# Second LSTM of a four-layer kernel: two steps a PSUM bank, two pairs of gates in the rows of a tile

## The chip, the cores and the metric

The kernel runs on one core of one Trainium2 chip. The engines of the core work side by side and wait for one another by semaphores: PE (TensorE, matrix products), VectorE (DVE), ScalarE (ACT), GpSimd (POOL), and SyncE (SP), which issues the DMAs. The metric is the device time of one launch in microseconds.

## The reference

Four layers stand one behind the other, each adding its result to x, of shape (4, 1024, 512): a sparsifier, an LSTM, a gated linear recurrence and a second LSTM. The change is in the last of them alone:

```python
xW = jnp.einsum('ntd,dg->ntg', x, Wx) + b
c0 = jnp.zeros_like(h0)
def step(carry, xw_t):
    prev_h, prev_c = carry
    A = xw_t + prev_h @ Wh
    i = jax.nn.sigmoid(A[:, 0:Hdim])
    f = jax.nn.sigmoid(A[:, Hdim:2 * Hdim])
    o = jax.nn.sigmoid(A[:, 2 * Hdim:3 * Hdim])
    g = jnp.tanh(A[:, 3 * Hdim:4 * Hdim])
    next_c = f * prev_c + i * g
    next_h = o * jnp.tanh(next_c)
    return ((next_h, next_c), next_h)
```

There are 4 batch rows, 1024 steps and 512 hidden units, so 2048 gate values for each batch row and step. A step needs the h of the step before.

## The kernel before, in words

`program` calls `load_and_sparsify`, `lstm` (the first LSTM; the gate products of the third layer run in it too), `gated_scan`, `lstm` again with the tag `q_` for the second LSTM, and `store`. Everything stays in SBUF. Only the loop of the second LSTM matters here. The names in the rows: `q_` is the second LSTM, `q_PA` and `q_PB` are the PSUM banks of its halves A and B (two banks each), `q_H` is h as fp16 in two parts, `q_HH` h as fp32, `q_XH` the two parts of x, `q_GT` the transposed gates, `q_PREA` and `q_PREB` the summed gates, `q_GBA` and `q_GBB` activated gates with the cell state, `q_PRA` and `q_PRB` the products, `q_SIGOA` the output gate, `q_TC` the tanh of the cell state.

**Halves.** The 512 units are cut into half A (`first`) and half B (`second`), 256 units with four gates each. A half is 8 column tiles of 128 gate values (`GA`), in the order g, i, f, o, two tiles each.

**Products (`bias_product` L441, `x_product` L446, `h_product` L452).** The small operand (h or x, at most 32 columns: 4 batch rows, a high and a low fp16 part, up to 4 steps) is the one that is loaded into the array, and the weights stream past it. The array is used as four column groups of 32 (`NJ` = 4): a set of four matmuls, one for each group j, gives 32 rows of PSUM each. Over k (four pieces of 128 inputs) and two fp16 parts of the weights, a half needs 8 sets of 256 streamed columns for h, 8 for x.

**Steps a bank.** A bank holds V = 4 steps: x and bias of four steps are put into it at once, while the other bank is used; then each step adds h to its own rows, 8 rows further on. `h_product` therefore loads 8, 16, 24 or 32 columns (`rows = 2 * B * (u + 1)`), all but the last 8 of them zero.

**PE's order (`a_round` L502).** Eight steps make a pass of the loop. In each step:

```python
pe.wait_ge(s["h_a"], now)
for k, part in of_first:
    h_product(first, v, u, k, part)
for k, part in in_between:
    h_product(second, v, u, k, part)
pe.wait_ge(s["h_b"], now)
for k, part in of_second:
    last = h_product(first, v, u, k, part)
last.then_inc(s["gates_a"], 1)
```

So A's half of h comes first (4 sets for half A, then `BETWEEN` = 3 sets for half B), then, when B's half of h is there, the 4 last sets of half A, the 5 last ones of half B, and 4 sets of x for the next bank.

**VectorE's order (`a_round` L740), 17 instructions a step.** Transposition of A's gates g, i, f (192 columns) and of o (64 columns), L692; sum of the two parts of h, L697; transposition of B's g, i, f; product L700 for A; one sum for A's o with B's g, i, f; cell state L703 for A; transposition and sum of B's o; then h of A (L710 fp32, L713 high part, L718 low part, with the product of B between), cell state and h of B. Each engine runs its instructions in the order written.

**ScalarE's order (L580).** tanh of A's g, i, f; sigmoid of A's o; tanh of A's cell state; the same three for B.

**GpSimd.** Every four steps it adds four steps of h to x (L433) and cuts the next four steps of x into parts (L396, L397, L400).

Of the kernel before, what the change touches and what calls it, by code (L numbers as in the profile page):

```python
# [12 lines left out]
F32 = mybir.dt.float32  # L13
F16 = mybir.dt.float16
BF16 = mybir.dt.bfloat16
I32 = mybir.dt.int32
ALU = mybir.AluOpType
ACT = mybir.ActivationFunctionType
AX = mybir.AxisListType

B, T, D = 4, 1024, 512
P = 128
NC = D // P
Q = 32
NJ = P // Q
G4 = 4 * D
NG = 4 * NC
# [4 lines left out]
XCOLS = T * B  # L32
# [3 lines left out]
SUMS = NC * B  # L36
PREP = 6
XTAIL = 2 * UB
NF = NC // 2
# [9 lines left out]
RUNS = ((0, 3, 1), (0, 0, 3), (NF, 3, 1), (NF, 0, 3))  # L49
GA = NG // 2  # L50
USUAL = (2.0 ** -6, 1.0)
H_SCALE = 2.0 ** 7
W_TOP = 2.0 ** 13
BIG = 3.0e38


class Sems:


    def __init__(self, nc, ctx, prefix, names):  # L60
        self.h = {n: ctx.enter_context(nc.semaphore(prefix + n)) for n in names.split()}
# [5 lines left out]
def in_chip_order():  # L67

    at = 0
    for chunk, gate, n in RUNS:  # L70
        yield at, slice(gate, gate + n), slice(chunk, chunk + NF)
        at += n * NF


def load_weight(dst, src, sp, sem, chunks=range(NC)):


    v = src.rearrange("(k p) (g m) -> p k g m", p=P, g=4)
    for k in chunks:
        for at, gates, units in in_chip_order():  # L80
            n = (gates.stop - gates.start) * NF
            sp.dma_start(dst[:, k, at * P:(at + n) * P].rearrange("p (g m) -> p g m", m=NF * P),
                         v[:, k, gates, units.start * P:units.stop * P]).then_inc(sem, 16)


def load_and_sparsify(nc, m, x, cond, lstm_loads, small):


    with ExitStack() as ctx:
# [108 lines left out]
        def _(dve):  # L198
            nc.vector.memset(m.one[:], 1.0).then_inc(s["zs"], 1)
            for a in ax:  # L200
                nc.vector.memset(a[:, T:T + 1], BIG).then_inc(s["zs"], 1)
            dve.wait_ge(s["zs"], 5)
# [579 lines left out]
            dve.wait_ge(s["xadd"], 2 * ROUNDS + 2)  # L782


class Front:


# [153 lines left out]
def store(nc, m, out):  # L941

    with ExitStack() as ctx:
        s = Sems(nc, ctx, "s_", "tp cpv cps out")
        tp = [ctx.enter_context(nc.psum_tensor(f"s_tp{i}", [P, 512], F32)) for i in range(8)]
        xo = m.xa_all[:, 0:B * TB * D].rearrange("p (n d) -> p n d", d=D)
        block = ctx.enter_context(nc.Block())

        @block.tensor
        def _(pe):  # L950
            for n in range(B * TB):
                b, tb = divmod(n, TB)
                if n >= 8:
                    pe.wait_ge(s["cpv"] if n % 2 == 0 else s["cps"], (n - 8) // 2 + 1)
                for c in range(NC):
                    src = m.xb[:, c, 0:XCOLS].rearrange("p (t b) -> p b t", b=B)[:, b, tb * P:(tb + 1) * P]
                    last = nc.tensor.transpose(tp[n % 8][:, c * P:(c + 1) * P], src, m.ident[:])  # L957
                last.then_inc(s["tp"], 1)

        @block.vector  # L960
        def _(dve):
            for n in range(0, B * TB, 2):
                dve.wait_ge(s["tp"], n + 1)
                nc.vector.tensor_copy(xo[:, n, :], tp[n % 8][:]).then_inc(s["cpv"], 1)

        @block.scalar
        def _(act):
            for n in range(1, B * TB, 2):
                act.wait_ge(s["tp"], n + 1)
                nc.scalar.activation(xo[:, n, :], tp[n % 8][:], ACT.Copy).then_inc(s["cps"], 1)  # L970

        @block.sync
        def _(sp):
            for n in range(0, B * TB, 2):
                b, tb = divmod(n, TB)
                sp.wait_ge(s["cpv"], n // 2 + 1)
                sp.wait_ge(s["cps"], n // 2 + 1)
                sp.dma_start(out[b, tb * P:(tb + 2) * P, :].rearrange("(n p) d -> p n d", p=P), xo[:, n:n + 2, :]).then_inc(s["out"], 16)
            sp.wait_ge(s["out"], 16 * (B * TB // 2))
# [34 lines left out]
def program(nc, x, cond, wx1, wh1, b1, wf, bf, wi, bi, wh, bh, wx3, wh3, b3, out):  # L1014
    with ExitStack() as ctx:
        m = Memory(nc, ctx)

        weights1, weights3 = m.lstm_weights(m.xb_all), m.lstm_weights(m.xa_all)
        front = Front(nc, m, (wf, wi, wh), (bf, bi, bh))

        ahead = ((NC - 1) * XCOLS - NC * G4) // G4
        load_and_sparsify(nc, m, x, cond, [(weights1[0], wx1), (weights1[1], wh1)], front.small)
        lstm(nc, m, "p_", m.xa_all, weights1, wh1, b1, NC, front)
        gated_scan(nc, m, front, m.xb_all[:, NC * XCOLS:], weights3, wx3, wh3, ahead)
        lstm(nc, m, "q_", m.xb_all, weights3, wh3, b3, ahead)
        store(nc, m, out)


# [21 lines left out]
```

## Time and profile before

| | us |
|---|---|
| median of 3 runs | 7597.12 |
| lowest, highest | 7595.23, 7598.28 |
| the profiled execution | 7595.71 |
| its span, from the first to the last instruction | 7593.9 |

The busy shares of the span are PE 72%, loads of PE's small operand (PEld) 58%, VectorE 74%, ScalarE 30%, GpSimd 10%. They are averages over four layers; the second LSTM's loop takes the last 3.5 ms or so. In the rows further down, times are in us, those of a timeline count from the start of the span, and `x16` is the number of instructions that a row merges: its duration runs from the first one's start to the last one's end. PE's duration of one matmul contains the way through the array, so matmuls overlap and the distance of their starts tells the rate.

### The profile page before, as it was taken

To read this page: it belongs to the slowest core of one execution; us is meant where nothing else is said; L and a number is where in the kernel's file an instruction comes from. 1 tells how busy PE (TensorE), PEld (TensorE's weight loads), DVE (VectorE), ACT (ScalarE), POOL (GpSimd) and SP (SyncE) were. 2 spreads that over 40 slices of the span, in tenths; PEclk is the share of its full clock that TensorE was granted. 3 is DMA by queue.
4 is the path that set the end of the run, shared out by engine and by line. 5 is a ranking of instruction groups with operands and counts; after the bars stand their busy time and mean duration, and the time that the engine had idled before them with its cause. 6 is when DMAs were issued, how large, how long until landed. Compare 5 with 4: busy or idle time off the path is not lost. (4 is left out here: it accounts for less than half of the span.)

```text
span 7593.9 us, 410522 instructions
## 1 busy us (share of the span) xinstructions
PE 5466.1 (72%) x171584; PEld 4380.9 (58%) x171584; DVE 5604.1 (74%) x36104; ACT 2249.0 (30%) x12975; POOL 758.9 (10%) x2112
## 2 busy tenths in 40 slices
PE   1688888888888888888705777777777777767776
PEld 1566666666666666666604555555555555555555
DVE  8777777777777777777796666766666666666666
ACT  5322222322232222222343222222222222222222
POOL 4100000000000000000001000000000000000000
PEclk5999999999999999999959999999999999999999
DMA  3011111111111111111220000000000000000001
GB/s 105 11 33 34 34 34 33 33 30 34 34 34 33 34 30 34 34 34 34 81 74 1 0 0 0 0 0 0 0 0 0 0 0 0 0 0 0 0 0 44
DMA packets 263704, 167.32 MB, mean 22 GB/s; under 512 B 14192, under 2 KB 252912, under 8 KB 262640
## 3 DMA queue, kind: packets, MB, share of 16 engines
q1 hardware_dynamic: 263664, 166.82, 7.2%
q8 instruction: 21, 0.34, 0.0%
q14 instruction: 19, 0.16, 0.0%
HBM read 44.60 MB, written 24.64 MB: 9 GB/s over the span
## 5 line engine op out<-in xcount | busy, mean ns | idle before, releaser
L455 PE MATMUL q_PA<-scratch,q_H 128*8 128x256 f16 (+1 forms) x32768 | 1258.1, 274 | 1057.4 <-DVE q_H L718 1057.4
L455 PE MATMUL p_PA<-scratch,p_H 128*8 128x256 f16 (+1 forms) x32768 | 1258.5, 274 | 642.1 <-DVE p_H L718 635.6
L455 PEld LDWEIGHTS q_PA<-scratch,q_H 128*8 128x8 f16 (+1 forms) x32768 | 647.1, 90 | 1486.6 <-DVE q_H L718 1345.3
L455 PE MATMUL p_PB<-scratch,p_H 128*8 128x256 f16 (+1 forms) x32768 | 1249.9, 273 | 0.0
L455 PE MATMUL q_PB<-scratch,q_H 128*8 128x256 f16 (+1 forms) x32768 | 1249.4, 273 | 0.0
L455 PEld LDWEIGHTS p_PA<-scratch,p_H 128*8 128x8 f16 (+1 forms) x32768 | 646.4, 90 | 1027.4 <-DVE p_H L718 882.6
L692 DVE STREAM_TRANSPOSE q_GT<-q_PA 128x192 f32<-128x192 f32 (+1 forms) x2048 | 526.3, 295 | 744.8 <-PE q_PA L455 744.8
L692 DVE STREAM_TRANSPOSE p_GT<-p_PA 128x192 f32<-128x192 f32 (+1 forms) x2048 | 518.1, 291 | 494.7 <-PE p_PA L455 494.7
L455 PEld LDWEIGHTS p_PB<-scratch,p_H 128*8 128x8 f16 (+1 forms) x32768 | 833.3, 92 | 61.4
L455 PEld LDWEIGHTS q_PB<-scratch,q_H 128*8 128x8 f16 (+1 forms) x32768 | 833.4, 92 | 61.0
L584 ACT ACTIVATE q_GBA<-q_PREA 128x24 f32<-128x24 f32 x1024 | 194.7, 190 | 1896.7 <-DVE q_PREA L697 1896.7
L584 ACT ACTIVATE p_GBA<-p_PREA 128x24 f32<-128x24 f32 x1024 | 194.7, 190 | 1780.9 <-DVE p_PREA L697 1780.9
L692 DVE STREAM_TRANSPOSE p_GT<-p_PB 128x192 f32<-128x192 f32 (+1 forms) x2048 | 639.2, 312 | 0.5 <-PE p_PB L455 0.5
L692 DVE STREAM_TRANSPOSE q_GT<-q_PB 128x192 f32<-128x192 f32 (+1 forms) x2048 | 638.9, 312 | 0.0
L534 PE MATMUL p_Z<-xa,xb 128*128 x2976 | 463.8, 292 | 0.0
L534 PEld LDWEIGHTS p_Z<-xa,xb 128*128 128x128 f32 x2976 | 369.3, 190 | 104.8 <-issue 104.8
L433 POOL TENSOR_TENSOR xa<-xa,p_HH 128x64 f32 x256 | 94.2, 368 | 3147.2 <-DVE p_H L718 3147.2
L433 POOL TENSOR_TENSOR xb<-xb,q_HH 128x64 f32 x256 | 81.8, 320 | 3163.1 <-DVE q_H L718 3163.1
L697 DVE TENSOR_TENSOR p_PREA<-p_GT 128x24 f32<-128x24 f32 (+1 forms) x2048 | 369.2, 180 | 34.9
L697 DVE TENSOR_TENSOR q_PREA<-q_GT 128x24 f32<-128x24 f32 (+1 forms) x2048 | 366.8, 179 | 34.9
L718 DVE SCALAR_TENSOR_TENSOR q_H<-q_HH,q_H 128x8 f16<-128x8 f32 x2048 | 341.9, 167 | 35.4
L718 DVE SCALAR_TENSOR_TENSOR p_H<-p_HH,p_H 128x8 f16<-128x8 f32 x2048 | 341.5, 167 | 35.4
(243 smaller groups left out, 9320.3 us busy)
## 6 DMA issues: line engine op xcount, KB each, us to landing
xb<-scratch SPq DMA_DIRECT2D x372, 256.0 KB, 2.9
kept<-p_NORM SPq DMA_DIRECT2D x124, 128.0 KB, 1.9
scratch<-in_x_dram SPq DMA_DIRECT2D x8, 1024.0 KB, 5.6
out_dram<-xa SPq DMA_DIRECT2D x16, 512.0 KB, 6.1
scratch<-kept SPq DMA_DIRECT2D x4, 1984.0 KB, 7.9
xb<-kept SPq DMA_DIRECT2D x3, 1984.0 KB, 21.4
xb<-in_L_cond_Wx_dram SPq DMA_DIRECT2D x8, 384.0 KB, 5.8
xb<-in_L_cond_Wh_dram SPq DMA_DIRECT2D x8, 384.0 KB, 5.6
```

The lines of the kernel that those rows point to most:

```text
L433: nc.gpsimd.tensor_tensor(here, here, HH[:, v].rearrange("p u (c b) -> p c u b", b=B), ALU.add).then_inc(s["xadd"], 1)
L455: last = nc.tensor.matmul(half.banks[buf][Q * j:Q * j + rows, 0:GA * Q], H[:, u, k, 0:rows], w16[:, part, k, j, half_cols(half)], start=False,
L534: last = nc.tensor.matmul(Z[:, w * AB:(w + 1) * AB], front.chunk(w)[:, k, :], xt[:, k, bass.ds(block * AB - AB, AB)], start=(k == 0), stop ...
L584: nc.scalar.activation(first.tanhs, first.pre_gif.rearrange("p (n m) -> p n m", n=3), ACT.Tanh, scale=half_scale).then_inc(s["g_a"], 1)
L692: return nc.vector.transpose(GT[:, lo:hi, :].rearrange("p g n -> p (g n)"), half.banks[v][:, (lo - half.at) * Q:(hi - half.at) * Q])
L697: return nc.vector.tensor_tensor(by_unit(dst), GT[:, lo:hi, at:at + B], GT[:, lo:hi, at + B:at + 2 * B], ALU.add)
L718: return nc.vector.scalar_tensor_tensor(nxt[:, :, B:2 * B], by_unit(HH[:, v, u, half.cols]), H_SCALE, nxt[:, :, 0:B], ALU.mult, ALU.subtract)
```

## The change

The second LSTM is no longer built by `lstm` but by a new function, `lstm_pairs`. What differs:

- **Two steps a bank for four.** A tile of 32 rows now holds 2 steps (u) x 2 pairs of gates (gg) x 2 parts x 4 batch rows. The 8 column tiles of a half become two groups of four tiles (gg = 0 is g, i; gg = 1 is f, o), both put into the same 128 columns of the bank, at different rows.
- **128 streamed columns for 256.** Each product exists twice, for gg = 0 and 1, with weights of 128 columns. The operand that is loaded is always 32 columns: a window into a wider, otherwise zero array (`H` of 56 columns, `XH`, `ONES` and `CS` of 40), placed so that the parts fall on the right rows.
- **One transposition and one sum a half.** A transposition of 128 columns takes all four gates of a half, and one sum of 32 elements writes g, i, f, o side by side. The separate treatment of o is gone, and with it the waits that coupled the halves.
- **B_SETS = 4** narrow sets of half B are done between A's and B's half of h, for 3 wide ones.
- **ScalarE** takes A's sigmoid straight behind A's tanh; B's tanh now has its own wait, for B's sum.
- **Loop.** A pass has 4 steps for 8. GpSimd cuts x into parts every 2 steps, half as much at a time, and adds h to x every 4 steps, once in a pass, whose wait on VectorE stands ahead of the first h of the pass.

```diff
+STEPS = 4
+B_SETS = 4
+X_COLS = 2 * B + Q
+H_AT = 3 * 2 * B
+H_COLS = H_AT + Q
...
+def lstm_pairs(nc, m, tag, x_all, weights, wh, b, wh_there):
...
+        H = sbt("H", [P, NC, H_COLS], F16)
+        HH = sbt("HH", [P, STEPS, NC * B])
...
+        in_rows = lambda a, gg: a[..., 2 * B - 2 * B * gg:2 * B - 2 * B * gg + Q]
+        h_rows = lambda k, u, gg: H[:, k, H_AT - 4 * B * u - 2 * B * gg:H_AT - 4 * B * u - 2 * B * gg + Q]
...
+            with pool.Fori(0, T // STEPS) as r:
+                for v in range(2):
+                    pool.wait_ge(s["xw"], pool.snap(r * 2 + (v + 1)))
+                    pool.wait_ge(s["xh"], pool.snap(r * 2 + (v + 2)))
+                    parts_of_x(xt_ahead[:, :, bass.ds(r * STEPS * B + v * 2 * B, 2 * B)], v, pool.snap(r * 2 + (v + 3)))
+                ready = pool.snap(r * STEPS + (STEPS + 1))
+                pool.wait_ge(s["h_a"], ready)
+                pool.wait_ge(s["h_b"], ready)
...
+            cols = lambda half, gg: slice((half.at + gg * 4) * Q, (half.at + gg * 4 + 4) * Q)
...
+            def h_product(half, buf, u, k, part, gg):
+                for j in range(NJ):
+                    last = nc.tensor.matmul(half.banks[buf][Q * j:Q * (j + 1), 0:4 * Q], h_rows(k, u, gg),
+                                            w16[:, part, k, j, cols(half, gg)], start=False,
+                                            stop=(k == NC - 1 and part == 1 and gg == 1), skip_group_check=True)
+                return last
+
+            x_order = [(half, k, part, gg) for half in (first, second) for k in range(NC) for part in range(2) for gg in range(2)]
+            of_first = [(k, part, gg) for k in first.ks for part in range(2) for gg in range(2)]
+            of_second = [(k, part, gg) for k in second.ks for part in range(2) for gg in range(2)]
+            in_between, rest = of_first[:B_SETS], of_first[B_SETS:]
...
+            with pe.Fori(0, T // STEPS) as r:
+                for v in range(2):
+                    for u in range(2):
+                        now = pe.snap(r * STEPS + (v * 2 + u + 1))
+                        pe.wait_ge(s["h_a"], now)
+                        for k, part, gg in of_first:
+                            h_product(first, v, u, k, part, gg)
+                        for k, part, gg in in_between:
+                            h_product(second, v, u, k, part, gg)
+                        pe.wait_ge(s["h_b"], now)
+                        for k, part, gg in of_second:
+                            last = h_product(first, v, u, k, part, gg)
+                        last.then_inc(s["gates_a"], 1)
+                        for k, part, gg in rest + of_second:
+                            last = h_product(second, v, u, k, part, gg)
+                        last.then_inc(s["gates_b"], 1)
+                        if u == 0:
+                            pe.wait_ge(s["xh"], pe.snap(r * 2 + (v + 2)))
+                            bias_product(first, 1 - v)
+                            bias_product(second, 1 - v)
+                        for half, k, part, gg in x_order[16 * u:16 * u + 16]:
+                            last = x_product(half, 1 - v, k, part, gg)
+                        if u == 1:
+                            last.then_inc(s["xw"], 1)
...
+            def transposed(half, v):
+                return nc.vector.transpose(blocks_of(half).rearrange("p g n -> p (g n)"), half.banks[v][:, 0:4 * Q])
+
+            def both_parts(half, u):
+                rows = blocks_of(half).rearrange("p n (u gg s b) -> p u s gg n b", u=2, gg=2, b=B)
+                return nc.vector.tensor_tensor(half.pre[:, 0:4 * M].rearrange("p (gg n b) -> p gg n b", gg=2, b=B),
+                                               rows[:, u, 0], rows[:, u, 1], ALU.add)
...
+                    dve.wait_ge(s["gates_a"], now)
+                    transposed(first, v).then_inc(s["tr_a"], 1)
+                    dve.wait_ge(s["tr_a"], now)
+                    both_parts(first, u).then_inc(s["pre_a"], 1)
+                    dve.wait_ge(s["gates_b"], now)
+                    transposed(second, v).then_inc(s["tr_b"], 1)
+                    dve.wait_ge(s["g_a"], now)
+                    multiply(first).then_inc(s["pr_a"], 1)
+                    dve.wait_ge(s["tr_b"], now)
+                    both_parts(second, u).then_inc(s["pre_b"], 1)
+                    dve.wait_ge(s["pr_a"], now)
+                    new_c(first).then_inc(s["c_a"], 1)
+                    if t == 0:
+                        dve.wait_ge(s["xadd"], dve.snap(r + 1))
+                    dve.wait_ge(s["tc_a"], now)
...
-        lstm(nc, m, "q_", m.xb_all, weights3, wh3, b3, ahead)
+        lstm_pairs(nc, m, "q_", m.xb_all, weights3, wh3, b3, ahead)
```

How the work of a step stands on PE and on VectorE is shown by the programs' own order. First PE in the second LSTM, one step of the loop before (the last of a bank; `32x256` is the loaded columns by the streamed ones, `x16` sixteen in a row; the second row of `q_PB` is the end of half B, the last row is x):

```order
L455 MATMUL q_PA<-scratch,q_H 32x256 x16
L455 MATMUL q_PB<-scratch,q_H 32x256 x12
L455 MATMUL q_PA<-scratch,q_H 32x256 x16
L455 MATMUL q_PB<-scratch,q_H 32x256 x20
L448 MATMUL q_PB<-xa,q_XH 32x256 x16
```

The same step of the loop after the change:

```order
L947 MATMUL q_PA<-scratch,q_H 32x128 x32
L947 MATMUL q_PB<-scratch,q_H 32x128 x16
L947 MATMUL q_PA<-scratch,q_H 32x128 x32
L947 MATMUL q_PB<-scratch,q_H 32x128 x48
L941 MATMUL q_PB<-xa,q_XH 32x128 x64
```

The streamed columns of the two halves stay the same; what half B does ahead of the second wait fell from 12 wide to 16 narrow matmuls, what it does behind it rose from 20 wide to 48 narrow ones, and the x products from 16 to 64.

VectorE before, from the transposition of A's gates to A's h:

```order
L692 STREAM_TRANSPOSE q_GT<-q_PA 128x192
L692 STREAM_TRANSPOSE q_GT<-q_PA 128x64
L697 TENSOR_TENSOR q_PREA<-q_GT 128x24
L692 STREAM_TRANSPOSE q_GT<-q_PB 128x192
L700 SCALAR_TENSOR_TENSOR q_PRA<-q_GBA 128x16
L697 TENSOR_TENSOR q_PREB<-q_GT 128x32
L703 SCALAR_TENSOR_TENSOR q_GBA<-q_PRA 128x8
L692 STREAM_TRANSPOSE q_GT<-q_PB 128x64
L697 TENSOR_TENSOR q_PREA<-q_GT 128x8
L710 TENSOR_TENSOR q_HH<-q_SIGOA,q_TC 128x8
```

The same stretch after the change:

```order
L1139 STREAM_TRANSPOSE q_GT<-q_PA 128x128
L1143 TENSOR_TENSOR q_PREA<-q_GT 128x32
L1139 STREAM_TRANSPOSE q_GT<-q_PB 128x128
L1147 SCALAR_TENSOR_TENSOR q_PRA<-q_GBA 128x16
L1143 TENSOR_TENSOR q_PREB<-q_GT 128x32
L1150 SCALAR_TENSOR_TENSOR q_GBA<-q_PRA 128x8
L1156 TENSOR_TENSOR q_HH<-q_SIGOA,q_TC 128x8
```

Three instructions left the stretch, two of them between A's cell state and A's h; B's transposition is still the one ahead of A's product.

## Rows read from the trace of the kernel before

**Rows 1.** Costliest groups of the page: busy, mean ns, idle before and releaser.

```profile
L455 PE MATMUL q_PA<-scratch,q_H 128*8 128x256 f16 (+1 forms) x32768 | 1258.1, 274 | 1057.4 <-DVE q_H L718 1057.4
...
L584 ACT ACTIVATE q_GBA<-q_PREA 128x24 f32<-128x24 f32 x1024 | 194.7, 190 | 1896.7 <-DVE q_PREA L697 1896.7
```

**Rows 2.** Busy time by stretch: stretch, us, PE, PEld, DVE, ACT, POOL, clock, DMA.

```profile
4100.00:5600.00 1500.00, 1051.20 (x35612) 836.39 (x35612) 1049.38 (x7382) 397.30 (x2605) 131.45 (x432) 1.00 0.00 0
```

**Rows 3.** Timeline, PE of one step: start, us, engine, instruction, count, idle before, releaser.

```profile
5600.02 0.34 PEld L455 LDWEIGHTS q_PA<-scratch,q_H 128*32 128x32 f16 x16
5600.03 0.61 PE L455 MATMUL q_PA<-scratch,q_H 128*32 128x256 f16 x16
...
5600.47 0.72 PE L455 MATMUL q_PB<-scratch,q_H 128*32 128x256 f16 x20
...
5601.02 0.61 PE L448 MATMUL q_PB<-xa,q_XH 128*32 128x256 f16 x16
...
5602.70 0.32 PEld L455 LDWEIGHTS q_PA<-scratch,q_H 128*8 128x8 f16 x16 [1.36 <-DVE q_H L718]
...
5603.47 0.21 PEld L455 LDWEIGHTS q_PA<-scratch,q_H 128*8 128x8 f16 x12
```

**Rows 4.** Timeline, VectorE and ScalarE of the same step.

```profile
5600.69 0.51 DVE L692 STREAM_TRANSPOSE q_GT<-q_PA 128x192 f32<-128x192 f32 x2 [0.73 <-PE q_PA L455]
...
5601.13 0.17 DVE L697 TENSOR_TENSOR q_PREA<-q_GT 128x24 f32<-128x24 f32 x1
5601.24 0.38 DVE L692 STREAM_TRANSPOSE q_GT<-q_PB 128x192 f32<-128x192 f32 x1
5601.34 0.19 ACT L584 ACTIVATE q_GBA<-q_PREA 128x24 f32<-128x24 f32 x1 [1.84 <-DVE q_PREA L697]
5601.56 0.18 DVE L700 SCALAR_TENSOR_TENSOR q_PRA<-q_GBA 128x16 f32<-128x16 f32 x1
5601.66 0.20 DVE L697 TENSOR_TENSOR q_PREB<-q_GT 128x32 f32<-128x32 f32 x1
5601.77 0.17 DVE L703 SCALAR_TENSOR_TENSOR q_GBA<-q_PRA 128x8 f32<-128x8 f32 x1
...
5601.97 0.18 ACT L589 ACTIVATE q_TC<-q_GBA 128x8 f32<-128x8 f32 x1
...
5602.13 0.18 DVE L697 TENSOR_TENSOR q_PREA<-q_GT 128x8 f32<-128x8 f32 x1
5602.22 0.16 DVE L710 TENSOR_TENSOR q_HH<-q_SIGOA,q_TC 128x8 f32<-128x8 f32 x1
```

**Rows 5.** Groups by shape, 5000 to 7000 us: busy, mean ns, idle before.

```profile
L692 DVE STREAM_TRANSPOSE q_GT<-q_PA 128x192 f32<-128x192 f32 x580 | 222.2, 383 | 419.4 <-PE q_PA L455 419.4
...
L455 PEld LDWEIGHTS q_PB<-scratch,q_H 128*32 128x32 f16 x4640 | 124.3, 97 | 2.4
...
L692 DVE STREAM_TRANSPOSE q_GT<-q_PA 128x64 f32<-128x64 f32 x579 | 119.8, 207 | 0.0
...
L697 DVE TENSOR_TENSOR q_PREB<-q_GT 128x32 f32<-128x32 f32 x579 | 114.5, 198 | 0.0
```

**Rows 6.** Timeline, the first step of a pass of eight.

```profile
5575.06 0.32 PEld L455 LDWEIGHTS q_PA<-scratch,q_H 128*8 128x8 f16 x16 [1.36 <-DVE q_H L718]
...
5576.82 0.32 POOL L397 TENSOR_TENSOR q_XH<-xb,q_SXB 128x64 f16<-128x64 f32 x1
...
5576.93 0.26 DVE L697 TENSOR_TENSOR q_PREA<-q_GT 128x24 f32<-128x24 f32 x1
...
5577.45 0.20 DVE L700 SCALAR_TENSOR_TENSOR q_PRA<-q_GBA 128x16 f32<-128x16 f32 x1
...
5578.61 0.11 PEld L455 LDWEIGHTS q_PA<-scratch,q_H 128*16 128x16 f16 x8 [1.25 <-DVE q_H L718]
```

**Rows 7.** DMA queues of the page: packets, MB, share of 16 engines.

```profile
q8 instruction: 21, 0.34, 0.0%
```

**Rows 8.** DMA issues: count, KB each, median us from issue to landing.

```profile
xb<-scratch SPq DMA_DIRECT2D x372, 256.0 KB, 2.9
...
q_BR<-q_BP SPq DMA_DIRECT2D x12, 1.0 KB, 1.7
```

297 lines of the change are left out of this document (added).

## The prediction

> **What bounds the kernel now.** I read the costliest groups first, to see who waits for whom, then the busy time by stretch, then one step of the second LSTM in order of time, the same instructions by shape, and last the first step of a loop pass.
>
> The second LSTM alternates between engines: its matmuls wait 1057.4 us for VectorE's write of q_H, and ScalarE waits 1896.7 us for VectorE's sums [rows 1]. No engine is full: in 1500 us of this stage PE is busy 1051.20, VectorE 1049.38, ScalarE 397.30 us, at granted clock 1.00, the 2.4 GHz level [rows 2]. So the end is set by the length of one step's chain, 1024 times, not by a sum of work.
>
> Take the step whose wait for the second half's h ends at 5600.02, and count from there, in us [rows 3, 4]. Matmuls go in sets of four (one per quarter of the columns of the array). Sixteen begin at 0.01 and the next row at 0.45, twenty there and the next row at 1.00: 0.109 to 0.110 a set. VectorE's transposition of half A begins at 0.67, of half B at 1.22, which is five sets later: both start as soon as PE is done. The product of A begins at 1.54, its cell state at 1.75, its h at 2.20; PE gets A's h at 2.68 and B's at 3.45. PE's seven sets in between (0.77) end just as B's h comes: both are on the path.
>
> A usual step is shorter by a hair: a pass of eight takes 27.64 (5575.06 to 5602.70), and its first step 3.55 (to 5578.61), since A's sum took 0.26 for 0.17 and the product 0.20 for 0.18 beside GpSimd's work on x [rows 3, 4, 6]. So the first step is about 0.10 too long, the other seven take 3.44, the mean is 3.455.
>
> **PE: twice the matmuls, each half as wide.** One step had 64 matmuls on h, now 128; x and bias go from 18 a step to 72. That is 200 for 82, or 50 sets for 20.5. What a set of 128 columns takes, no row shows. Of the 0.1093 measured at 256 columns, 0.1067 is 256 columns at 2.4 GHz and 0.0026 is left. Lower bound: half, 0.0547. Upper bound: the weight load of a set's matmul, 0.097 [rows 5], if the next set can't start before it has ended, so 0.099. I take 0.0533 + 0.0026 = 0.056, as the wider set is nearest and its first matmul starts 0.01 after the first load [rows 3], not after 0.097: loads and matmuls are pipelined.
>
> Half A's last part is eight sets for four: its last set begins at 0.01 + 7 x 0.056 = 0.40 (before 0.34). Its own duration falls by the 128 columns, 0.053. So A's transposition starts at 0.67 + 0.06 - 0.053 = 0.68. Half B follows with twelve sets for five, because B_SETS = 4 narrow sets are done early where BETWEEN = 3 wide ones were: 12 x 0.056 = 0.67 for 0.55. B's transposition: 1.35, before 1.22. All of PE's work after B's h, 36 to 40 sets, takes at most 2.24 and is over before A's next h (2.69, below): the x products stay covered.
>
> **VectorE: fewer instructions, but one stands in the way.** A step loses three of 17: the separate transpositions of 64 columns and the third sum. The transpositions took 0.383 for 192 columns and 0.207 for 64 [rows 5], so 0.295 for 128. The pair of A took 0.51 in all [rows 4], so the second one began 0.08 before the first one's end: VectorE is held for the duration less 0.08, here 0.22. Sums of 32 elements took 0.198 [rows 5].
>
> A's path: 0.68 + 0.295 + 0.035 (next start after an end) + 0.20 (sum) + 0.035 + 0.19 (ScalarE's tanh [rows 4]) + 0.03 = 1.465, for 1.54 before: a gain of 0.075. But VectorE's program has B's transposition ahead of A's product, with a wait for B's matmuls, and all that VectorE has still to do is queued behind it, A's product first, for which ScalarE and then PE wait. It frees the engine at 1.35 + 0.22 = 1.57. The product starts then, 0.03 later than before. **What the shorter transposition gives, PE's later half B takes.**
>
> From there: the cell state follows at 1.57 + 0.18 + 0.035 = 1.785, or behind B's sum, which starts at 1.35 + 0.295 + 0.03 = 1.675 and holds VectorE 0.11 (from 5601.66 to 5601.77 [rows 4]): 1.79. Then 0.20 to ScalarE's tanh, 0.18, 0.035: A's h starts at 2.205, before 2.20. (Before, A's h stood behind the sum of B's last gate at 5602.13, which is gone: that pays back 0.035.) From there nothing changes: 0.48 to A's h on PE (2.69), 1.25 to B's (3.46). PE's twelve sets from 2.69 end at 3.36 and are hidden in that wait. **Step: 3.46 for 3.45, so 0.01 longer.**
>
> **Loops and GpSimd.** A pass has four steps for eight, so the long first step could come twice as often. Its price was 0.10, mostly A's sum; now A's sum has about 0.10 of room before it delays the product. I take nothing for it (bounds: 0 and 0.10 in each pass, 0.026 a step; it cost 0.013 so far). GpSimd's second batch of x now starts when PE has done a pair's x products, in mid-step, beside instructions of eight elements; the product of sixteen lost 0.02 [rows 6], so I put 0.02 in four steps, 0.005 a step. New zeroing by GpSimd ahead of the loop is a handful of instructions: nothing.
>
> **Sum.** Usual step 3.44 + 0.01 + 0.005, so about 3.46 for a mean of 3.455. To one digit more, 0.008 a step: 1024 x 0.008 = 8 us. The profiled execution took 7595.7 (span 7593.9), the median of the runs is 7597.1: 7605 on the median. What a measurement can tell from no change is 0.2%, 15 us.
>
> **Rivals.**
> 1. *Narrow sets cost more than their columns (slower).* Every ns beyond 0.056 a set moves B's transposition by 19 ns a step (seven intervals of A, twelve of B), 19 us in all; it decides, by 0.2%, from 0.0564 a set on. Two mechanisms. (a) Supply: 400 loads and matmuls in a step must come at 7 ns each, where the widest stretch shows 0.109 / 8 = 13.7. For enough speed: eight loads start within 0.02 of one another after a wait [rows 6], but that is a burst. Against: no row shows it for long. At 0.060 to 0.070, 7680 to 7880. (b) The load of 0.097 is not hidden: 50 x 0.099 = 4.95 a step, PE itself is the bound, 9130. Against it is the start 0.01 after the load.
> The Trainium skill, TensorE: Matmul & The Clock Gate, Back-to-back issue gap, gives 81 ns a matmul as sustained for pairs of load and matmul at 128 columns, against 56 for the isolated gap. At 256 columns this trace follows its isolated gap (262 cycles, 109 ns). By 81 ns a set, an estimate from that page, PE would need 4.05 and the time would be about 8210.
> 2. *The gain of the transpositions arrives (faster).* If 128 columns hold VectorE no longer than 64 did (0.13), A's product starts at 1.48, 0.09 earlier: 7515. If a set takes 0.0547 or less, 19 x 0.0013 = 0.025: 7580. For it: three instructions less. Against it: B's later matmuls, which only PE can shorten.
> 3. *The loop no longer stays loaded.* A pass is 1600 loads and matmuls for 1312. So far instructions are fetched 21 times in the whole span on that queue [rows 7], so passes are not fetched again. If each of the 256 were, at the 1.7 to 2.9 us that DMAs here take to land [rows 8], 8040 to 8350.
>
> **How the numbers follow.** Forecast as worked out, between 7575 and 7640 for 10 ns of rounding and the loop's bounds: 0.52. Rival 2, 7505 to 7575: 0.17. Rival 1a, 7640 to 7900: 0.16; rival 1b and what lies between 0.070 and 0.099: 0.12; rival 3: 0.03. The range leaves out 1b, rival 3 (0.15) and the lowest end of rival 2 (0.03): 7525 to 7900. Within 0.2% (7582 to 7612) lies over half of the forecast case and a little of rival 2, 0.29; below it 0.21; above it 0.50, the rest of the forecast case and rivals 1 and 3. The likeliest case's own range is 7575 to 7640.
>
> **What would show it.** Right: sets at 0.056, twenty of them between B's h and the last one of half B; A's product starting 0.22 after the start of B's transposition with ScalarE's tanh ended 0.1 earlier; PE waiting some 0.1 for B's h; transpositions of 0.295; a step of 3.46. Wrong: sets at more than 0.058 in the timeline (rival 1); A's product held by ScalarE rather than by the transposition (rival 2); instruction packets by the hundred (rival 3).

## The result, and the profile after

The changed kernel takes 7650.57 us (median of 4 runs, 7647.15 to 7652.46) for 7597.70 before (4 runs, 7595.23 to 7601.50): a ratio of 1.0069, with a 95% interval of [1.0051, 1.0086]. It is slower by 53 us; the forecast was 8 us slower. The span of the profiled execution is 7645.3 us for 7593.9, so 51.4 us are to be found in the traces.

The groups that answer to [rows 1] and, from the groups by shape between 5000 and 7000 us, to [rows 5] (busy, mean ns, idle before and its releaser):

```profile
L947 PE MATMUL q_PA<-scratch,q_H 128*32 128x128 f16 x65536 | 1291.4, 220 | 439.7 <-DVE q_H L1163 436.9
...
L1039 ACT ACTIVATE q_GBA<-q_PREA 128x24 f32<-128x24 f32 x1024 | 195.2, 191 | 1844.3 <-DVE q_PREA L1143 1844.3
```

```profile
L1139 DVE STREAM_TRANSPOSE q_GT<-q_PB 128x128 f32<-128x128 f32 x572 | 181.4, 317 | 68.3
...
L1143 DVE TENSOR_TENSOR q_PREA<-q_GT 128x32 f32<-128x32 f32 x572 | 114.1, 200 | 19.5
```

The stretch that answers to [rows 2] (us; PE, PEld, DVE, ACT, POOL; granted clock; DMA):

```profile
4100.00:5600.00 1500.00, 1316.63 (x85749) 1204.43 (x85740) 884.49 (x5998) 339.60 (x2571) 189.70 (x749) 1.00 0.00 0
```

VectorE lost 165 us of its work in these 1500 us and PE took on 265, at the same granted clock (1.00, the 2.4 GHz level). The sums of busy time do not say that the kernel is slower; the chain of one step does. This is PE and then VectorE and ScalarE in the timeline of a step that is the first of its pass, from the release of B's h at 5602.04 on; the last VectorE row is the same instruction one step later:

```profile
5601.27 0.63 PE L947 MATMUL q_PA<-scratch,q_H 128*32 128x128 f16 x32 [0.51 <-DVE q_H L1163]
5601.73 0.40 PE L947 MATMUL q_PB<-scratch,q_H 128*32 128x128 f16 x16
5602.04 0.63 PE L947 MATMUL q_PA<-scratch,q_H 128*32 128x128 f16 x32
5602.50 0.84 PE L947 MATMUL q_PB<-scratch,q_H 128*32 128x128 f16 x48
5603.17 0.28 PE L936 MATMUL q_PA<-q_BR,q_ONES 128*32 128x128 bf16 x8
...
5604.82 0.63 PE L947 MATMUL q_PA<-scratch,q_H 128*32 128x128 f16 x32 [0.37 <-DVE q_H L1163]
...
5605.59 0.63 PE L947 MATMUL q_PA<-scratch,q_H 128*32 128x128 f16 x31
```

```profile
5602.73 0.32 DVE L1139 STREAM_TRANSPOSE q_GT<-q_PA 128x128 f32<-128x128 f32 x1 [0.74 <-PE q_PA L947]
5603.08 0.20 DVE L1143 TENSOR_TENSOR q_PREA<-q_GT 128x32 f32<-128x32 f32 x1
5603.39 0.32 DVE L1139 STREAM_TRANSPOSE q_GT<-q_PB 128x128 f32<-128x128 f32 x1
5603.63 0.13 DVE L1147 SCALAR_TENSOR_TENSOR q_PRA<-q_GBA 128x16 f32<-128x16 f32 x1
5603.75 0.20 DVE L1143 TENSOR_TENSOR q_PREB<-q_GT 128x32 f32<-128x32 f32 x1
5603.86 0.16 DVE L1150 SCALAR_TENSOR_TENSOR q_GBA<-q_PRA 128x8 f32<-128x8 f32 x1
5604.33 0.16 DVE L1156 TENSOR_TENSOR q_HH<-q_SIGOA,q_TC 128x8 f32<-128x8 f32 x1 [0.32 <-ACT q_TC L1043]
...
5607.81 0.16 DVE L1156 TENSOR_TENSOR q_HH<-q_SIGOA,q_TC 128x8 f32<-128x8 f32 x1 [0.25 <-ACT q_TC L1043]
```

```profile
5603.31 0.19 ACT L1039 ACTIVATE q_GBA<-q_PREA 128x24 f32<-128x24 f32 x1 [1.79 <-DVE q_PREA L1143]
...
5604.05 0.18 ACT L1043 ACTIVATE q_TC<-q_GBA 128x8 f32<-128x8 f32 x1 [0.48 <-DVE q_GBA L1150]
```

Read three things here. ScalarE's tanh is done at 5603.31 + 0.19 = 5603.50, but VectorE begins A's product only at 5603.63, 0.24 after it began B's transposition: the product waits in VectorE's queue, not for ScalarE. Half B's 48 later matmuls run from 5602.50 to where the next group starts, 5603.17, and B's transposition can't start before they are through. And A's h follows a pause of 0.32 in this step, of 0.25 in the next.

From one wait for A's h to the next, averaged over the passes, the four steps of a pass take 3.553, 3.500, 3.472 and 3.476 us. Before, the first of eight took 3.550 and the others 3.437 to 3.445, mean 3.4545. The very first pass of the new loop takes 21.96 for 14.00. PE there stands still five times, 8.0 us in all, waiting for nothing that the profile shows (timeline of PE, first pass, the four longest):

```profile
4035.16 0.85 PE L941 MATMUL q_PB<-xa,q_XH 128*32 128x128 f16 x46 [1.76 <-issue]
...
4038.98 0.85 PE L947 MATMUL q_PB<-scratch,q_H 128*32 128x128 f16 x47 [1.85 <-issue]
...
4042.42 0.63 PE L947 MATMUL q_PA<-scratch,q_H 128*32 128x128 f16 x32 [1.47 <-issue]
...
4046.15 1.08 PE L941 MATMUL q_PB<-xa,q_XH 128*32 128x128 f16 x64 [1.76 <-issue]
```

The queue that answers to [rows 7] has 23 packets for 21. Five of them move in this stretch (4028 to 4046 us), and each of the five stops ends 1.3 to 1.5 us after one of them has landed (packets, MB, share of 16 engines):

```profile
q8 instruction: 5, 0.08, 1.8%
```

### The profile page after: what moved, and what is told of

Its sections match the earlier page's. It is cut to its first block and busy times, and to the rows that moved or that the text cites. A ratio compares the mean times of both kernels' runs of the same rounds, so it can differ in the third digit from the quotient of the medians.

```text
span 7645.3 us, 652846 instructions
## 1 busy us (share of the span) xinstructions
PE 6131.3 (80%) x292552; PEld 5290.9 (69%) x292552; DVE 5242.2 (69%) x33032; ACT 2123.6 (28%) x12975; POOL 901.9 (12%) x2882
## 5 line engine op out<-in xcount | busy, mean ns | idle before, releaser
L947 PE MATMUL q_PA<-scratch,q_H 128*32 128x128 f16 x65536 | 1291.4, 220 | 439.7 <-DVE q_H L1163 436.9
L947 PEld LDWEIGHTS q_PA<-scratch,q_H 128*32 128x32 f16 x65536 | 934.3, 96 | 707.1 <-DVE q_H L1163 615.3
L947 PE MATMUL q_PB<-scratch,q_H 128*32 128x128 f16 x65536 | 1270.3, 219 | 2.0 <-issue 1.9
L947 PEld LDWEIGHTS q_PB<-scratch,q_H 128*32 128x32 f16 x65536 | 1020.1, 97 | 2.3 <-issue 2.3
L1139 DVE STREAM_TRANSPOSE q_GT<-q_PA 128x128 f32<-128x128 f32 x1024 | 324.5, 317 | 764.1 <-PE q_PA L947 764.1
L941 PE MATMUL q_PA<-xa,q_XH 128*32 128x128 f16 x32832 | 547.8, 219 | 10.3 <-issue 10.3
L941 PE MATMUL q_PB<-xa,q_XH 128*32 128x128 f16 x32832 | 548.4, 219 | 3.5 <-issue 3.5
L941 PEld LDWEIGHTS q_PA<-xa,q_XH 128*32 128x32 f16 x32832 | 485.1, 97 | 10.6 <-issue 10.6
L941 PEld LDWEIGHTS q_PB<-xa,q_XH 128*32 128x32 f16 x32832 | 485.7, 97 | 3.8 <-issue 3.8
L1139 DVE STREAM_TRANSPOSE q_GT<-q_PB 128x128 f32<-128x128 f32 x1024 | 324.7, 317 | 124.7 <-PE q_PB L947 2.6
```

Source lines behind the costliest of these rows:

```text
L941: last = nc.tensor.matmul(half.banks[buf][Q * j:Q * (j + 1), 0:4 * Q], in_rows(XH[:, buf, k], gg), wx16[:, k, part, j, cols(half, gg)], st ...
L947: last = nc.tensor.matmul(half.banks[buf][Q * j:Q * (j + 1), 0:4 * Q], h_rows(k, u, gg), w16[:, part, k, j, cols(half, gg)], start=False, ...
L1139: return nc.vector.transpose(blocks_of(half).rearrange("p g n -> p (g n)"), half.banks[v][:, 0:4 * Q])
```

## The experiments

My theory after reading this had four causes: (a) A's product waits behind B's transposition, and that for twelve sets of half B; (b) in the first step of a pass VectorE waits once more for GpSimd, ahead of A's h; (c) GpSimd's second batch of x slows the second step; (d) the loop's first pass is fetched while it runs. Times are medians, ratios are to the kernel before, steps are means over the passes in us.

| kernel | 1st step | 2nd | 3rd | 4th | us | ratio and interval |
|---|---|---|---|---|---|---|
| changed | 3.553 | 3.500 | 3.472 | 3.476 | 7650.57 | 1.0069 [1.0051, 1.0086] |
| xadd_head | 3.479 | 3.502 | 3.473 | 3.479 | 7633.05 | 1.0048 [1.0031, 1.0064] |
| pool_late | 3.550 | 3.480 | 3.479 | 3.480 | 7646.48 | 1.0065 [1.0049, 1.0082] |
| sets2 | 3.659 | 3.614 | 3.585 | 3.591 | 7764.54 | 1.0222 [1.0205, 1.0239] |
| sets6 | 3.458 | 3.411 | 3.387 | 3.387 | 7557.69 | 0.9949 [0.9933, 0.9966] |
| all5 | 3.428 | 3.422 | 3.426 | 3.424 | 7572.68 | 0.9966 [0.9953, 0.9979] |
| all6 | 3.389 | 3.387 | 3.389 | 3.387 | 7534.50 | 0.9916 [0.9902, 0.9929] |
| all7 | 3.441 | 3.441 | 3.442 | 3.441 | 7586.38 | 0.9992 [0.9983, 1.0002] |

**Half B's early sets, fewer and more.**

```diff
-B_SETS = 4
+B_SETS = 2
```

(and, in a kernel of its own, 6 for 4)

> Edit: B_SETS = 2 for 4, so fourteen of half B's sets follow after B's h, for twelve. Theory (half B's matmuls hold A's product through VectorE's order): B's transposition and A's product 0.112 us later, a step of 3.61 us for 3.500, 115 us more, about 7765 us. Rival (they don't): the wait for B's h takes up the two sets and the time stays at 7650.

> Edit: B_SETS = 6 for 4, so six of half B's eight sets on A's h are done before PE's wait for B's h, and half B's matmuls after it are ten sets for twelve. Theory (A's product waits for B's transposition, which waits for these twelve sets): B's transposition begins 0.112 us earlier, A's product about 0.09 earlier, where ScalarE's tanh becomes the last to come; PE's fourteen sets, 0.79 us, are 0.02 longer than the wait for B's h, so the step is 0.065 to 0.09 us shorter, 3.41 to 3.44 on the mean for 3.500, and the time 7558 to 7585 us. Rival (the step is set by the transposition's own 0.317 us and by VectorE's and ScalarE's chain, or by how many sets PE must do after B's h in all): no change, 7650, or some 20 us more for PE's late wait.

Both came out as the theory has it: two sets later cost 0.112 a step (3.612 for 3.500 on the mean), 0.056 each; two sets earlier give 0.089. With six sets PE's wait for B's h leaves no room, and A's product waits for ScalarE, not for B's transposition (the kernel with seven sets, below, tells these two apart). VectorE in that kernel, in the fourth step of a pass:

```profile
5600.47 0.32 DVE L1139 STREAM_TRANSPOSE q_GT<-q_PA 128x128 f32<-128x128 f32 x1 [0.75 <-PE q_PA L947]
5600.82 0.20 DVE L1143 TENSOR_TENSOR q_PREA<-q_GT 128x32 f32<-128x32 f32 x1
5601.03 0.32 DVE L1139 STREAM_TRANSPOSE q_GT<-q_PB 128x128 f32<-128x128 f32 x1
5601.28 0.18 DVE L1147 SCALAR_TENSOR_TENSOR q_PRA<-q_GBA 128x16 f32<-128x16 f32 x1
...
5601.90 0.16 DVE L1156 TENSOR_TENSOR q_HH<-q_SIGOA,q_TC 128x8 f32<-128x8 f32 x1 [0.24 <-ACT q_TC L1043]
```

B's transposition now starts 0.56 after A's, when half B's ten later sets are through (10 x 0.056), where it was 0.67 after (twelve sets); the product starts 0.81 after A's transposition for 0.91, all four on the mean. That is (a): an order of VectorE in which A's product stands behind B's transposition, and a constant that gives half B too few early sets. The constant was varied; the order was left as it is in every run.

**The wait for GpSimd's addition.**

```diff
+                    if t == 0:
+                        dve.wait_ge(s["xadd"], dve.snap(r + 1))
                     dve.wait_ge(s["gates_a"], now)
...
-                    if t == 0:
-                        dve.wait_ge(s["xadd"], dve.snap(r + 1))
                     dve.wait_ge(s["tc_a"], now)
```

> Edit: in the first step of a pass, VectorE's wait for GpSimd's addition of h (semaphore xadd) stands at the head of the step again, before its wait for half A's matmuls, as in the kernel before, and no longer ahead of A's h. Theory (two waits on one instruction become a wait of its own after the tanh has come, some 0.07 us, in the one place of the step where VectorE is late): the first step of a pass falls from 3.553 to about 3.475 us, the other three stay at 3.500, 3.472 and 3.476; 256 passes x 0.075 = 19 us less, about 7631 us. Rival (the first step is long for GpSimd's work at the start of a pass, as in the kernel before): the first step stays at 3.55 and the time at 7650.

The first step falls by 0.074, the others stay within 0.003: (b) holds, 17.5 us of 19 expected. GpSimd's addition had long been done, as its timeline in the changed kernel shows (the first row; the other two are its batch of x, beside A's sum):

```profile
5602.23 0.32 POOL L927 TENSOR_TENSOR xb<-xb,q_HH 128x64 f32 x1 [7.37 <-DVE q_H L1163]
5602.76 0.25 POOL L890 TENSOR_TENSOR q_XC<-xb,q_SXB 128x32 f32<-128x32 f32 x1 [0.20 <-issue]
5602.97 0.25 POOL L891 TENSOR_TENSOR q_XH<-xb,q_SXB 128x32 f16<-128x32 f32 x1
```

A's h starts only at 5604.33, so the wait cost for where it stood. The trace has a wait of VectorE of its own there, at 5604.27, 0.04 after ScalarE's tanh has ended, which is where A's h starts in other steps, and A's h follows it by 0.07; why it takes that long was not tried by itself. Four steps of this kernel in a row show the short pause, one of which must be the first of a pass:

```profile
5600.01 0.16 DVE L1156 TENSOR_TENSOR q_HH<-q_SIGOA,q_TC 128x8 f32<-128x8 f32 x1 [0.25 <-ACT q_TC L1043]
...
5603.49 0.16 DVE L1156 TENSOR_TENSOR q_HH<-q_SIGOA,q_TC 128x8 f32<-128x8 f32 x1 [0.25 <-ACT q_TC L1043]
...
5606.99 0.16 DVE L1156 TENSOR_TENSOR q_HH<-q_SIGOA,q_TC 128x8 f32<-128x8 f32 x1 [0.25 <-ACT q_TC L1043]
...
5610.47 0.16 DVE L1156 TENSOR_TENSOR q_HH<-q_SIGOA,q_TC 128x8 f32<-128x8 f32 x1 [0.25 <-ACT q_TC L1043]
```

**GpSimd's second batch.**

```diff
                 for v in range(2):
+                    if v == 1:
+                        pool.wait_ge(s["h_b"], pool.snap(r * STEPS + 3))
```

> Edit: GpSimd's second batch of x in a pass also waits for B's h of the pass's second step, so that it runs in the first part of the third step, beside matmuls, and no longer beside the writing of A's h. Theory (the second step is 0.026 us longer than the third because A's h parts are written beside GpSimd's work, 0.192 for 0.166): the second step falls from 3.500 to about 3.474, the others stay, 256 x 0.026 = 7 us less, about 7644 us. Rival (the second step is longer for another reason, such as PE's x products or the turn of the bank): it stays at 3.500. A third outcome: the batch now slows A's sum in the third step, and what the second step gains the third loses.

The second step falls by 0.020, but the third gains 0.007 and the fourth 0.004, so the mean falls by 0.003 and the total by 4 us, less than its interval. The low part of A's h takes 0.167 again, for 0.191 in the second step of the changed kernel: GpSimd's work is the cause, as the theory says. It looks as if the batch cost something in its new place, but that is the count: GpSimd delayed A's h by more than B's, and a step counted from a late A's h is short. Counted from one wait for B's h to the next, the four steps of the changed kernel take 3.550, 3.492, 3.480 and 3.478, those of this one 3.550, 3.479, 3.480 and 3.479. So (c) holds, the batch costs 0.013 a pass and not 0.026, and in its new place it costs nothing that these steps show.

**The price of a transposition.** Sixteen pairs of them ahead of the loop, each pair after a wait, the second of a pair with none:

```diff
+            dve.wait_ge(s["xw"], 1)
+            flat = GT[:].rearrange("p g n -> p (g n)")
+            done = 0
+            for _ in range(4):
+                for n in (32, 64, 96, 128):
+                    places = (0, 128)
+                    if done:
+                        dve.wait_ge(s["px"], done)
+                    for half, at in zip((first, second), places):
+                        nc.vector.transpose(flat[:, at:at + n], half.banks[0][:, 0:n]).then_inc(s["px"], 1)
+                        done += 1
+            dve.wait_ge(s["px"], done)
```

> Edit: ahead of the loop VectorE does sixteen pairs of transpositions that nothing uses, of 32, 64, 96 and 128 columns of a bank, each pair after a wait for the pair before, the second of a pair without a wait. Theory by the line through 64 columns (0.207 us) and 192 (0.383): 0.163, 0.207, 0.251 and 0.295. By the 0.317 that the changed kernel shows for 128 columns: a step somewhere between 64 and 128 columns, or 0.110 for 64 columns, so 0.152, 0.207, 0.262 and 0.317. From start to start within a pair: duration less 0.077, as between the start of B's transposition and A's product in the changed kernel, so 0.24 for 128 columns; my prediction took 0.22. A few us in the total.

VectorE's timeline of that kernel, one round of the four sizes:

```profile
4033.11 0.22 DVE L1142 STREAM_TRANSPOSE q_GT<-q_PA 128x32 f32<-128x32 f32 x1
4033.25 0.17 DVE L1142 STREAM_TRANSPOSE q_GT<-q_PB 128x32 f32<-128x32 f32 x1
4033.46 0.25 DVE L1142 STREAM_TRANSPOSE q_GT<-q_PA 128x64 f32<-128x64 f32 x1
4033.63 0.21 DVE L1142 STREAM_TRANSPOSE q_GT<-q_PB 128x64 f32<-128x64 f32 x1
4033.88 0.28 DVE L1142 STREAM_TRANSPOSE q_GT<-q_PA 128x96 f32<-128x96 f32 x1
4034.08 0.24 DVE L1142 STREAM_TRANSPOSE q_GT<-q_PB 128x96 f32<-128x96 f32 x1
4034.36 0.32 DVE L1142 STREAM_TRANSPOSE q_GT<-q_PA 128x128 f32<-128x128 f32 x1
4034.60 0.27 DVE L1142 STREAM_TRANSPOSE q_GT<-q_PB 128x128 f32<-128x128 f32 x1
```

The 0.24 from start to start was right; of the durations both expectations were wrong, since there are two prices. After a wait it is 0.217, 0.250, 0.282 and 0.318 for 32, 64, 96 and 128 columns, 0.033 to 0.034 for each 32; right behind another transposition it is 0.043 less, 0.174, 0.207, 0.240 and 0.274. The next one starts 0.140, 0.174, 0.207 and 0.240 after a start. In [rows 5] the 0.383 of 192 columns was one after a wait (0.318 + 2 x 0.033 = 0.384), the 0.207 of 64 columns one behind another, with 0.0 idle before it. A line through both joins two kinds. The idle column of such a row does not tell them apart. Half B's 192 columns, with a wait for half B's matmuls ahead of them in the program, also show 0.0 and took 0.382; its 64 columns, without a wait but behind A's cell state, took 0.242, which is neither price (before, groups by shape, 5000 to 7000 us):

```profile
L692 DVE STREAM_TRANSPOSE q_GT<-q_PB 128x192 f32<-128x192 f32 x579 | 220.9, 382 | 0.0
...
L692 DVE STREAM_TRANSPOSE q_GT<-q_PB 128x64 f32<-128x64 f32 x579 | 140.4, 242 | 0.0
```

The total of this kernel, from one run, is 7661.87 us, 11 more than the changed kernel's median.

**The three edits together.** B_SETS, the place of the wait and GpSimd's wait, with 6, 5 and 7 early sets.

> Edit: the three edits together: B_SETS = 6, VectorE's wait for GpSimd's addition at the head of the step, GpSimd's second batch of x after B's h of the second step. If the three causes are independent: from the steps of B_SETS = 6 alone (3.458, 3.411, 3.387, 3.387 us) the first loses 0.074 and the second 0.02, the third and fourth gain 0.004 to 0.007; mean 3.389 and 1024 x 0.022 = 22 us less, about 7536 us, 0.8% less than the kernel before. If the waits only take each other's place (the product now waits for ScalarE, so what VectorE gains there is lost): 7558.

> Edit: as the kernel with all three edits, with B_SETS = 5. Theory (until ScalarE's tanh is the last to come, A's product follows half B's matmuls, 0.056 us a set): from 4 to 6 sets the step fell by 0.09, not by 2 x 0.056, so the first set gives 0.056 and the second 0.033; with 5 sets the step is 0.033 longer than with 6, 34 us, about 7570 us. Rival (a PE that comes late to B's h takes back part of the second set): 5 sets are as good as 6, 7536.

> Edit: as the kernel with all three edits, with B_SETS = 7: fifteen sets between A's h and the wait for B's h. Theory (the wait for B's h covers 0.768 us, and from fourteen sets, 0.79, on each further set puts TensorE late): all that follows B's h moves by one set, the step is 0.056 us longer than with six sets, 3.444, some 57 us more: about 7592 us. Rival (half A's eight later sets would still end in time, since A's transposition waits for something else): the step stays at 3.388 and the time at 7535.

The three causes add up: 7534.5 for 7536 expected, all four steps alike, 0.84% faster than the kernel before and the fastest of all. Five sets cost 0.037 a step more than six, seven 0.053 more. With seven, PE's matmuls on B's h begin 0.848 after those on A's h, for 0.792 with six, so PE is late there by a whole set, and A's transposition with it. B's transposition comes earlier, 0.50 behind A's, but A's product stays 0.81 behind A's transposition: it now waits for ScalarE's tanh. VectorE with seven sets:

```profile
5602.24 0.32 DVE L1141 STREAM_TRANSPOSE q_GT<-q_PA 128x128 f32<-128x128 f32 x1 [0.81 <-PE q_PA L949]
...
5602.74 0.32 DVE L1141 STREAM_TRANSPOSE q_GT<-q_PB 128x128 f32<-128x128 f32 x1
5603.05 0.18 DVE L1149 SCALAR_TENSOR_TENSOR q_PRA<-q_GBA 128x16 f32<-128x16 f32 x1
```

Six is where the fourteen narrow sets between the halves take about what PE's wait lasts (14 x 0.056 = 0.78 for 0.77). That is as many columns as the kernel before had there: seven sets of twice the width, also 0.77. The changed kernel's constant, 4, is worth two of the three wide sets that half B had there.

**Twice as many steps in a pass.**

```diff
-STEPS = 4
+STEPS = 8
...
-                for v in range(2):
+                for pair in range(STEPS // 2):
                     for u in range(2):
+                        v = pair % 2
```

(with the buffers, the counts of the waits and GpSimd's loop to match)

> Edit: eight steps a loop pass for four (two turns of the two banks), so a pass of TensorE's loop is 3200 loads and matmuls for 1600. In the changed kernel the first pass of the loop is 8 us longer than the others, with TensorE idle for nothing that the profile shows (1.4 to 2.1 us at a time), between instruction packets. Theory (instructions are fetched on the first pass and the loop stays loaded): the first pass loses about 16 us for 8; after it one step in eight is 3.553, three are 3.500 and four about 3.474, mean 3.494, 7 us less: about 7652 us in all. Rival (3200 no longer stay loaded, so every pass stalls as the first one did): 128 x 16 us more, some 9650 us, and instruction packets by the thousand.

It takes 10160.48 us (4 runs, ratio 1.3376 [1.3356, 1.3397]): the rival. The step is 5.95 us on the mean, PE stands still for nothing that the profile shows, and instruction packets move in every pass. PE's two longest sums of such waits between 5000 and 7000 us (total, times, longest), and the instruction queue of the whole run:

```profile
PE q_PA L947 <- issue: 317.6, 160, 4.3
PE q_PB L947 <- issue: 253.5, 195, 2.1
```

```profile
q8 instruction: 1807, 29.61, 1.2%
```

1807 packets are 14 for each of the 128 passes (588 in the 42 passes of this stretch, of whose 2000 us PE stands still in this way for 823; the granted clock there is 0.94 on the mean for 1.00); the changed kernel has none at all in this stretch, and 23 in its whole span. So (d): a pass of 1600 loads and matmuls stays loaded after the first time, one of 3200 does not. Fetched, the 3200 come in 8 x 5.95 = 47.6 us, 67 a us. The changed kernel's first pass had 1600 in 21.96, 73 a us, and needs 114 a us; the kernel before needs 1312 in 27.6, 48 a us, and its first pass loses only 0.45 us. That a rate of supply lies between is what these numbers suggest; it was not varied. The Trainium skill (Runtime: NRT & Kernel Launch, Instruction fetch mechanics) gives PE room for 2048 instructions, refilled in blocks of 256: 1600 and 3200 lie on its two sides, and it gives such a block 16 KiB, where 29.61 MB in 1807 packets are 16.4 KB each. It also calls the cost of crossing a block mostly hidden; this run shows the contrary for a loop of short matmuls, with 47.6 us a pass for the 28 that eight steps take when nothing is fetched.

## Where the prediction was right and wrong

The time lies inside the range, on the side that had the most chance, but outside the likeliest case's own 7575 to 7640. What the 51.4 us of span consist of, with the forecast's 8 us first:

| term | forecast | measured | us beyond the forecast |
|---|---|---|---|
| usual step (all but the first in pool_late) | 3.4575 (3.4545 + 0.008, less 0.005 for GpSimd) | 3.479 | 0.0215 x 1024 = 22 |
| GpSimd's second batch, once a pass | 0.02 | 0.013 | - 0.007 x 256 = - 1.8 |
| first step of a pass, beyond the usual | 0 | 0.074 | 0.074 x 256 = 18.9 |
| first pass of the loop | 0 | 7.96, before 0.45 | 7.5 |
| ahead of the loop and behind it | 0 | - 1.7 and - 1.0 | - 2.7 |

Together 43.9 beside the 8, for the 43.4 that are wanted.

The 8 us themselves do not come out of the forecast's own terms. Its sum reads 3.44 + 0.01 + 0.005, which is 3.455, the mean of the kernel before, so no change; without rounding the step of 3.455 up to 3.46 it would be 5 us less. The 0.008 "to one digit more" has no working. What the working gave was no change to within its rounding, and that the stated figure lay on the slow side was luck.

- **PE, right.** The twelve sets from 5602.50 to 5603.17 take 0.0558 each, for 0.056; A's transposition at 0.69 (forecast 0.68), B's at 1.35 (1.35). Narrow sets cost no more than their columns, and rival 1 falls in both forms. With it falls the estimate by the sustained 81 ns a matmul that the Trainium skill (TensorE: Matmul & The Clock Gate, Back-to-back issue gap) gives at 128 columns: the sets here, of four matmuls with loads of 32 columns, follow at its isolated gap, 56 ns.
- **The hold by B's transposition, right in kind.** The product starts behind it and not with ScalarE's tanh, 0.13 after that has ended. The kernels with two and six early sets show that it is half B's later matmuls that set the start. Rival 2 falls with it.
- **The price of the transposition, mis-sized.** 0.317 for 0.295, and VectorE held for 0.24 instead of 0.22: the product at 1.59 for 1.57, the cell state at 1.82 for 1.79, A's h on PE at 2.71 for 2.69 in the third and fourth step. The failed step is the interpolation between 64 and 192 columns of [rows 5], where one had waited and the other had not. The program showed it, which has no wait between A's two transpositions.
- **Room ahead of B's h, read rightly but not used.** I priced the twelve sets rightly at 0.67 and PE's wait at 0.1 (the four sets that begin at 5601.73 need 0.22, and the next matmuls come at 5602.04), but took them as given. The two facts together say that six early sets fit.
- **The moved wait, missed.** That VectorE's wait for GpSimd's addition goes from the head of the step to A's h stood in the diff; the sum has no term for it. I asked only whether GpSimd would be late. It is not, yet the wait costs 0.074 once a pass. What I did reason on, GpSimd's batch beside A's sum, is right: the sum at 5603.08 takes 0.20 with GpSimd at work, and the long first step of [rows 6] is gone. Another one, 0.074 for 0.11, stands in its place, twice as often.
- **Rival 3, half right.** I read the packets of [rows 7] as nothing to pay. The loop stays loaded, so 23 packets it is, but PE pays 7.5 us for them in the first pass, and steps8 shows that the next doubling would have cost 2.5 ms.

## What to carry over

When an instruction's size is halved, every constant that counts such instructions has to be looked at again: the early sets of half B went from 3 wide ones to 4 narrow ones, and that alone made of a gain of 38 us (7557.69 for 7595.33 with six) a loss of 53; with the two waits put right too, the gain is 64 (7534.50 for 7598.51). A wait that is always satisfied is not free where its engine is already late; put it where the engine idles anyway. And take prices only from instructions that wait in the same way; the program says which do, the idle column of a row need not.

## What I had not expected of the hardware

- A transposition on VectorE takes 0.043 us less right behind another one than after a wait, at each of four sizes (0.274 for 0.318 at 128 columns).
- TensorE takes 1600 loads and matmuls a pass without a fetch after the first pass. In the first it stands still for 1.2 to 1.9 us at a time, and gets through 73 a us; with 3200 a pass, fetched each time, through 67.
- A's product takes 0.133 us when it starts with ScalarE long done, and 0.176 when it starts just behind ScalarE's tanh (the kernel with six early sets): the same instruction, 0.043 apart, the same difference as between the two kinds of transposition.
